# Five moves in the row order of a MetaFormer layer: Gram matmuls, n sums, forget products, B sums, exponentials

## The edit

Five places of phase 1 are reordered; the arithmetic and the instruction shapes stay the same.

- TensorE, Gram matmuls: `ah(3)` is issued ahead of both `add_gram` halves; it stood between them.
- TensorE, n sums: the two KK matmuls are issued first, on the earlier step "n2", then the two K1 matmuls on "dk1"; both halves waited on "dk1" before.
- TensorE, B sums: `bx(2)` and `bx(3)` are both issued after the third transposed group; they stood after the first and the second.
- GpSimd: the forget products wait in addition for the last scalar part of the row before.
- ScalarE: the two exponentials and their table load are issued ahead of the two copies of the n sums out of PSUM; they stood behind them.

```diff
 def n1():
-    pe.wait_ge(chain, chain_at(r, "dk1", ALL))
-    for h in range(2):
-        for t in (KK, K1):
+    for src in (KK, K1):
+        if src is K1:
+            pe.wait_ge(chain, chain_at(r, "dk1", ALL))
+        else:
+            pe.wait_ge(chain, chain_at(r, "n2", ALL))
+        for h in range(2):
             last = nc.tensor.matmul(psA[h]..., ident[:, :],
-                                    t[:, h * HB:(h + 1) * HB, :]..., start=t is KK, stop=t is not KK)
-        last.then_inc(n_sums, 1)
+                                    src[:, h * HB:(h + 1) * HB, :]..., start=src is KK, stop=src is not KK)
+            if src is not KK:
+                last.then_inc(n_sums, 1)
...
                 last.then_inc(xn_turned, 1)
-                if g < 2 and has_chain(r):
-                    bx(g + 2)
+                if g == 2 and has_chain(r):
+                    bx(2)
+                    bx(3)
...
     if has_chain(r):
         ah(2)
+    if has_chain(r):
+        ah(3)
     if has_last(r):
         add_gram(0)
-    if has_chain(r):
-        ah(3)
-    if has_last(r):
         add_gram(1)
...
     def forget_pair(dst, op, done):
         pool.wait_ge(gate_read, UNITS * (r + 1))
         if from_row(r, 1):
             pool.wait_ge(traces, 2 * r)
+            pool.wait_ge(chain, chain_at(r - 1, "scalar_part", 1))
...
     gates(0, UNITS)
+    if has_next(r):
+        act.preload_act_table_set("natural_log_exp_and_others")
+        act.wait_ge(gate_read, UNITS * (r + 2))
+        for h in range(2):
+            nc.scalar.activation(halves(SP, h), halves(SP, h), ACT.Exp, scale=-1.0).then_inc(soft_exp, 1)
     if has_chain(r):
         for h in range(2):
             act.wait_ge(n_sums, 2 * r + h + 1)
             nc.scalar.activation(halves(AC, h)..., psA[h]..., ACT.Identity, scale=-1.0, bias=1.0).then_inc(squares, 1)
-    if has_next(r):
-        act.preload_act_table_set("natural_log_exp_and_others")
-        act.wait_ge(gate_read, UNITS * (r + 2))
-        for h in range(2):
-            nc.scalar.activation(halves(SP, h), halves(SP, h), ACT.Exp, scale=-1.0).then_inc(soft_exp, 1)
```

More of the change, by code:

```diff
@@ L294, in n1 @@
                     def n1():
-                        pe.wait_ge(chain, chain_at(r, "dk1", ALL))
-                        for h in range(2):
-                            for t in (KK, K1):
+                        for src in (KK, K1):
[4 more added lines that the diff above has]
+                            for h in range(2):
                                 last = nc.tensor.matmul(psA[h][:, :, :].rearrange("p a b -> p (a b)"), ident[:, :],
-                                                        t[:, h * HB:(h + 1) * HB, :].rearrange("p b c -> p (b c)"), start=t is KK, stop=t is not KK)
-                            last.then_inc(n_sums, 1)
+                                                        src[:, h * HB:(h + 1) * HB, :].rearrange("p b c -> p (b c)"), start=src is KK, stop=src is not KK)
+                                if src is not KK:
+                                    last.then_inc(n_sums, 1)
                     def add_gram(half):
@@ L349, in row @@
                         ah(2)
-                    if has_last(r):
-                        add_gram(0)
                     if has_chain(r):
@@ L354, in row @@
                     if has_last(r):
+                        add_gram(0)
                         add_gram(1)
```

## The program it belongs to

```python
# x: (16, 128, 128, 128) = batch, row, column, channel; C = 64, T = 16 steps
def _L0_conv_ref(x_ri, Wf, bf, Wi, bi, Wd, bd, A_real, A_imag, B_real, B_imag):
    forget_gate = sigmoid(x_ri @ Wf + bf + 2.0)
    input_gate  = sigmoid(x_ri @ Wi + bi)
    delta       = softplus(x_ri @ Wd + bd) * 0.1
    # (Ar, Ai), (Br, Bi): scaled 2-D spectra of the 7x7 taps, one value per row, column, channel
    Bx_r = Br * x_r - Bi * x_i;   Bx_i = Br * x_i + Bi * x_r
    inp  = delta * input_gate * Bx
    def step(h, _):                                       # 16 times
        Ah_r = Ar * h_r - Ai * h_i;   Ah_i = Ar * h_i + Ai * h_r
        return fg_r * Ah_r + inp_r, fg_i * Ah_i + inp_i

x = x + _L0_conv_ref(_ln_c(x), ...)                       # phase 1
t = t + _L0_ffn_ref(_ln_t(t), W, V, gamma, beta)          # phase 2: batch norm, then a recurrence over T
```

## Where the time went without the edit

| | |
|---|---|
| median of 3 runs | 9342.2 us (9340.47 to 9344.34) |
| profiled execution, time / span | 9347.53 us / 9345.3 us |
| VectorE (DVE) busy | 7746.5 us (83%) |
| TensorE matmuls (PE) busy | 6556.7 us (70%) |
| ScalarE (ACT) busy | 5868.0 us (63%) |
| GpSimd (POOL) busy | 2145.8 us (23%) |

### Profiler output for the unedited kernel

One profiled execution on the slowest core, in us unless ns is written; L12 is line 12 of the kernel. 1 busy time (PEld: TensorE's weight loads), 2 busy tenths in 40 slices (PEclk: granted clock), 3 DMA queues, 4 the chain that ended last, 5 costly groups with the idle time before them and its releaser, 6 DMA issues. The chain is left out here.

```text
span 9345.3 us, 119802 instructions
## 1 busy us (share of the span) xinstructions
PE 6556.7 (70%) x32270; PEld 4584.5 (49%) x32270; DVE 7746.5 (83%) x14951; ACT 5868.0 (63%) x11508; POOL 2145.8 (23%) x1157
## 2 busy tenths in 40 slices
PE   6666666666666666666666666666666765999998
PEld 3444444444444444444444444444444443888887
DVE  8888888888888888888888888888988886666665
ACT  6666666666666666666666666666666664555554
POOL 2232222222222222222222222222222221000000
PEclk8888887888888888888888788888888887999999
DMA  2332323223233322333322233223333233788887
GB/s 69 69 72 67 73 70 74 69 67 73 69 74 74 70 70 69 72 71 74 74 65 69 69 74 74 65 69 71 73 74 71 66 72 80 184 198 202 198 196 165
DMA packets 975064, 830.63 MB, mean 89 GB/s; under 512 B 76368, under 2 KB 892496, under 8 KB 958032
## 3 DMA queue, kind: packets, MB, share of 16 engines
q1 hardware_dynamic: 900688, 554.81, 22.0%
q0 software_dynamic: 73728, 268.47, 15.3%
HBM read 284.13 MB, written 270.53 MB: 59 GB/s over the span
## 5 line engine op out<-in xcount | busy, mean ns | idle before, releaser
L270 PE MATMUL ps_add<-prod_a,ident 128*128 128x512 f32 x2048 | 1337.2, 741 | 1823.3 <-DVE prod_b L689 1761.9
L321 PEld LDWEIGHTS ps_gate<-gate_w,xn_t 128*128 128x128 f32 x12288 | 1413.7, 192 | 61.9 <-issue 61.9
L270 PEld LDWEIGHTS ps_add<-prod_a,ident 128*128 128x128 f32 x2048 | 407.8, 233 | 2111.0 <-DVE prod_b L689 1731.4
L321 PE MATMUL ps_gate<-gate_w,xn_t 128*128 128x128 f32 x12288 | 1435.7, 275 | 0.4 <-ACT forget L441 0.4
L270 PE MATMUL ps_add<-prod_b,ident 128*128 128x512 f32 x2048 | 1190.6, 666 | 0.0
L388 POOL DMA_DIRECT2D x_row<-prod_a x256 | 228.5, 895 | 3602.4 <-DVE prod_a L775 3570.5
L479 ACT ACTIVATE xn<-x_row,nmr_x,rstd_x 128x128 f32<-128x128 f32 x2048 | 827.4, 482 | 212.0 <-DVE prod_b L689 212.0
L307 PE MATMUL ps_gram<-ln_x 128*128 128x129 f32 x4096 | 608.9, 310 | 415.7 <-ACT ln_x L487 415.7
L776 DVE TENSOR_TENSOR inp_vec<-inp_vec,trace 128x1024 f32<-128x1024 f32 x256 | 770.5, 3021 | 145.7 <-ACT trace L542 145.2
L307 PEld LDWEIGHTS ps_gram<-ln_x 128*128 128x128 f32 x4096 | 570.1, 220 | 606.0 <-ACT ln_x L487 548.2
L659 DVE TENSOR_TENSOR prod_a<-ps_add,forget 128x512 f32<-128x512 f32 x512 | 338.8, 681 | 604.0 <-PE ps_add L270 604.0
(11 more groups left out here) (150 smaller groups left out, 14869.8 us busy)
## 6 DMA issues: line engine op xcount, KB each, us to landing
x_block<-x_dram SPq DMA_DIRECT2D x264, 512.0 KB, 5.8
x_row<-in_x_dram SPq DMA_DIRECT2D x256, 512.0 KB, 5.2
x_row<-prod_a POOLq DMA_DIRECT2D x256, 512.0 KB, 6.1
x_row<-inp_vec POOLq DMA_DIRECT2D x256, 512.0 KB, 4.9
x_dram<-x_row SPq DMA_DIRECT2D x128, 1024.0 KB, 3.9
out_dram<-out_half SPq DMA_DIRECT2D x1024, 128.0 KB, 3.1
dft_row<-in_dft_dram SPq DMA_DIRECT2D x128, 64.0 KB, 5.1
norm_block<-norm_dram SPq DMA_DIRECT2D x132, 16.0 KB, 3.9
```

The source lines that it names most:

```text
L270: last = nc.tensor.matmul(psA[bank][:, :, :], ident[:, :], four(t, g), start=t is terms[0], stop=t is terms[-1])
L321: last = nc.tensor.matmul(psG[:, u % 4, b * C:(b + 1) * C], XNT[:, 4 * g + b, :], wg[:, k * C:(k + 1) * C], start=True, stop=True)
```

## Expected

VectorE was taken to set the pace of phase 1, 60.5 us per row. Terms -3.7 + 2 - 4.5 + 1.7 + 2 = -2.5 us per row, times 128 about -320 us, gave 9022 us; predicted 9020, range 8840 to 9170.

## Measured

Run time went down by 2.4%.

The changed kernel takes 9110.45 us (median of 3 runs, 9107.55 to 9114.16) where the kernel before took 9342.2 us: a ratio of 0.9755, 95% interval 0.9736 to 0.9775. That is 232 us less, or 1.8 us for each of the 128 rows.

What follows compares the result with a forecast made beforehand.

Steps and rivals of the forecast that it cites:

- The scalar part's stall: VectorE's scalar part, slowed while GpSimd runs the forget products beside it: the new wait removes this, -3.7 us per row.
- The stall of the small sums: VectorE's small two-input sums after the norm statistics stall for the rest of GpSimd's moved products: +2 us per row.
- The rival: GpSimd blocks VectorE its whole 5.4 us, statistics included: 3.4 us more, +0.9 per row, about 9457 us; chance of slower 0.08.
- The wait for the A sums: VectorE's wait for ah(3), 72.1 us over 16 rows, removed by issuing it ahead of the Gram matmuls: -4.5 us per row.
- The B sums: Sums of groups 2 and 3 stand behind a transpose needing ScalarE's copies; VectorE waits longer: +1.7 us per row.
- The wait ahead of the scalar part: VectorE's wait at the row's end, as gates end no earlier and exponentials precede n-sum copies: 1.0 to about 3, +2 us.

## Review

### Why the prediction was right

It gave 9020 us with a range of 8840 to 9170, and faster; the time is 9110.45 us. The sum forecast was -2.5 us per row, and 232 us over 128 rows are -1.8.

**The main cause.** Two of the five moves carry the gain: the fourth A sum ahead of the Gram matmuls and GpSimd's forget products behind the scalar part. With these two alone the kernel took 8550.18 us, 772 us under the kernel before beside it. Two others take much of it back: with the B sums alone put back in their old places the changed kernel took 8812.23 us instead of 9110.45, with the exponentials alone put back 8962.04 us, with both put back 8587.07 us, 523 us less. The fifth, the new order of the n sums, cost 37 us more in a kernel without those two; the forecast had no term for it.

**The scalar part's stall** was forecast to go, -3.7 us per row, and it went: 1222 ns instead of 3059, twice per row. That GpSimd's products are the cause was read from their overlap; it is shown by adding a product of 2.33 us behind them, which made the changed kernel 2.25 us per row slower and stretched a 16-column VectorE sum to 2.37 us. The Trainium skill states this in "SBUF — State Buffer", section "Who interferes with whom": a VectorE instruction with two SBUF inputs contends with a GpSimd instruction that reads SBUF, and the loser blocks. The traces agree for these products: the norm statistics with one input kept their 3.18 us beside them, and a VectorE sum with one of its inputs in PSUM took its usual 0.69 us beside a coefficient product of 2.36 us on GpSimd (in the kernel with the forget product between the two coefficient products). For one other GpSimd instruction they do not; it is shown at the end.

**The stall of the small sums** was forecast at +2 us and is +1.2 us per row (2 x (799 - 180) ns). GpSimd is done earlier than was summed, as its products take 2.34 us there instead of the 2.7 that they took beside a contending VectorE. The rival, in which GpSimd holds VectorE for both products and the norm statistics too, did not come about: the statistics kept their 3.18 us.

**The wait for the A sums** was forecast to go, -4.5 us, and it is gone from the trace. That move alone brought 495 us, 3.9 us per row.

**The B sums** were forecast to make VectorE wait 1.7 us longer, as they now stand behind a transpose that needs ScalarE's copies; they cost 2.2 us in the waits (3.7 against 1.47 per row). The forecast does not say how the 1.7 came about, and it has no term for the clock. In one row of the trace TensorE's granted clock was 1.00 in the 4 us that hold the second of the four sums, and VectorE then waited 1.86 and 1.03 us, 1.4 us more than before; in the next it was 0.72, the transposes started later, and the waits were 3.13 and 1.02 us, 2.7 more.

**The wait ahead of the scalar part** was forecast at +2 us and is +2.8 us (64.7 us over 17 rows against 15.9 over 16). The forecast had it from two things, gates that end no earlier and exponentials that now stand ahead of the copies. Both are there. In the kernel before, TensorE was done with the gates and waited for VectorE's chain before the n sums (3000 to 4000 us):

```profile
PE ps_add L299 <- DVE forget_sum L772: 41.3, 17, 2.7
```

After, this wait is in the list no more: the n sums follow the gates at once, as VectorE has got there before them. That is the doing of the fourth A sum: with it alone moved, and the n sums in their old order, this wait is gone as well. The exponentials are the smaller part: with them alone put back the wait was still 2.7 us per row, so they account for 1.1 of the 2.8. The other 1.7 was not taken apart; with the fourth A sum put back, so that VectorE comes 4.5 us later, the wait was zero.

So the terms measure -3.67 + 1.24 - 4.51 + 2.22 + 2.81 = -1.91 us per row, or -244 us, where -232 was measured. The two losses were sized too small by 0.5 and 0.8 us, the stall of the small sums too large by 0.8; the errors cancel in part, which is luck, and 90 us are left.

What the sum did not say is that its terms lean on each other. With the fourth A sum put back, the changed kernel lost 75 us only, because VectorE then waits there instead of ahead of the scalar part. With the forget products' wait taken out it lost 69 us: the products then start while VectorE waits ahead of the scalar part, stall it by 2.4 us per row instead of 3.7, and no longer stall the small sums.

### What to carry to other kernels

When several moves come in one change, the single undo of each tells only what it is worth beside the others: here a move worth 495 us alone showed 75 us when undone, because a later wait took its place. Look for a stall inside busy time: the same shape on the same engine with two and a half times the mean (3059 against 1221 ns) was a sharing cost here, and it could be moved beside instructions that do not share. Before an instruction is moved ahead of another on an in-order engine, ask which of the two the critical engine waits for next.

### What the runs showed that was not expected

GpSimd and VectorE do not always change hands in the same way. With a third GpSimd product added behind the two, a VectorE sum that had waited 1.5 us ran between the second and the third, and only the next sum waited for the third. In the kernel before, one instruction of the scalar part waited out both products; it was done 1.1 us after the second ended:

```profile
3195.35 6.39 DVE L776 TENSOR_TENSOR inp_vec<-inp_vec,trace 128x1024 f32<-128x1024 f32 x1 [0.82 <-ACT trace L542]
```

```profile
3195.68 2.67 POOL L381 TENSOR_TENSOR forget_prod<-forget 128x1024 f32<-128x1024 f32 x1
3197.99 2.66 POOL L381 TENSOR_TENSOR forget_sum<-forget 128x1024 f32<-128x1024 f32 x1
```

In the row after it the pair took 1.23 and 2.41 us, so the 3059 ns are a mean over very different rows. What decides who goes first was not tried.

Not every GpSimd instruction stalls VectorE. In the changed kernel the power of a 128x16 tile spans 3.70 us, and products of two SBUF tiles on VectorE in the same time keep their 1.2 us (one of them shown):

```profile
3018.95 3.70 POOL L416 TENSOR_TENSOR rstd_x<-var,minus_half 128x16 f32<-128x16 f32 x1 [4.86 <-DVE var L647]
```

```profile
3019.78 1.24 DVE L666 TENSOR_TENSOR prod_b<-inp_vec,coef 128x1024 f32<-128x1024 f32 x1
```

Why it does not was not tried.

The lower clock fell on different instructions in different rows. With the second Gram half issued behind the n sums, the same gate matmuls after the same 2.45 us of idleness took 9.04 us in one row and 7.41 in the next; with that half ahead of them, the low clock was seen on the Gram half itself, 3.64 us instead of 2.05. The move brought 87 us where 240 were expected; that it cost clock is not shown (mean 0.879 without it, 0.880 with it). What the traces show is that the gates also wait for ScalarE to read the ones before them, and in a row at full clock that read ends only 1.5 us before the time at which they started without the move.
